# A transformer layer on eight cores: larger weight chunks in two projections, a fused last stage, a third probability buffer and contiguous small loads

## The chip, the cores and the metric

The kernel runs on one Trainium2 chip as one program on all 8 NeuronCores. No core talks to another. The cores sit on two dies (0 to 3 and 4 to 7). The metric is the device time in microseconds of the slowest core. Each core has five engines with in-order instruction streams: TensorE (PE; its weight loads are shown as PEld), VectorE (DVE), ScalarE (ACT), GpSimd (POOL) and SyncE (SP), which here only issues DMAs.

## The reference

```python
x = x + layernorm(attn(layernorm(x)))      # Wq, Wk, Wv, Wo, biases; 32 query heads, 4 KV heads, head size 128
x = x + layernorm(ffn(layernorm(x)))       # h @ W.T + b, plus a LoRA term of rank 8, 16, 32 or 64,
                                           # whose rank is picked per token by a gate (top 1 of 4)
```

The input x is (2, 4096, 4096) in float32, all weights are float32 and the attention is over the whole sequence of 4096. The layer norms are `(x - mean) / sqrt(var + 1e-5)`.

## The kernel before

Each core owns 1024 tokens of one batch entry (4 cores per entry) and computes K and V for all 4096 tokens of that entry itself. Activations lie feature-major: 32 blocks ("mb") of 128 features by 1024 tokens. Matmuls are bf16, and the float32 weights are cast on the chip by DVE. Stages are separated by `bar`, in which every engine waits for all semaphores. All orders and waits are written out by hand: `w(engine, semaphore, value)` is a wait that blocks everything behind it on that engine, `inc` counts a semaphore up. The stages, in order:

- `ph0` loads constants. The gate weights `gwt_l` (runs of 4 floats) and the LoRA weights `at_l` (runs of 64 floats) are loaded in rearranged form (L346, L347), then POOL casts them (L349, L350).
- `ph1_slice`, four times: load 1024 tokens, norm statistics, normalise, K and V projections with weight chunks of 4 blocks (`QCHUNK`, 256 KB), two buffers. `ph2` does the same for Q.
- `ph3` is attention, 32 heads by 32 key chunks, n = 0 to 1023. PE emits `pv_emit(n)` and then `score_emit(n + 2)`. `score_emit(n)` (L587, two matmuls) needs the exponentials of n-2, since there are two score areas in PSUM. ACT does two exponentials for each n (L617, L619) after score n (`sSC`) and after pv n-2 (`sPV`), whose buffer of `probs` they overwrite. `pv_emit(n)` (L599, eight matmuls) needs the exponentials of n. At the end of a head DVE normalises (L626, L628), and the next head's first pv waits for it.
- `ph35` transposes the attention output. `ph4a` is `wproj` with Wo, `ph4b` norm and residual, `ph5a` the gate, `ph5b` is `wproj` with the FFN weight and two LoRA matmuls per block (L687).
- `wproj`, for each of 32 output blocks mb and each of 8 chunks ch (it = 8·mb + ch): SP loads a 256 KB chunk into one of four `wbuf32` (L666) once the cast four chunks ago is done; DVE casts it into one of four `wbufbf` (L672) once the matmuls of chunk it-4 are done, where the code asks for chunk it-3 to be done (`em[it - 3]`); PE does 8 matmuls (L678). After the block ACT adds the bias (L697), DVE squares (L704), POOL casts (L713), PE sums both over the features (L717, L721), and POOL stores the block to `ysc` (L726). These four matmuls stand in PE's order ahead of the next block's, and L704 stands in DVE's order ahead of the next block's casts.
- `ph5c` ends the kernel. First loop, 32 blocks: SP loads `y_sb` (L903) and `inbuf` (L904), 512 KB each, up to two blocks ahead; DVE adds (L910), POOL multiplies (L913), DVE adds (L916), POOL stores the block to the scratch `x2sc` (L919). After a barrier the second loop, for 8 chunks of 128 tokens: SP loads 2 MB from `x2sc` into `x2col` (L927), 32 PE transposes (L936) with a DVE copy each (L941) into the only `oslab`, and POOL stores 2 MB in whole rows of `out` (L944). The copies of the next chunk wait for that store.

Of the kernel before, what the change touches and what calls it, by code (L numbers as in the profile page):

```python
# [77 lines left out]
ADR["x2col"] = ADR["D"] + 16384  # L78
ADR["oslab"] = ADR["D"] + 49152
# [3 lines left out]
ADR["nrm"] = ADR["F"] + 4096  # L83
# [17 lines left out]
class Builder:  # L101
# [10 lines left out]
    def declare(self, es):  # L112
# [7 lines left out]
        din("at_l", [NMB, 128, 64]); din("bt_l", [64, D]); din("gwt_l", [D, 4])  # L120
# [8 lines left out]
        t["x2sc"] = nc.dram_tensor("x2sc", [NMB, 128, TOK], F32, kind="Internal").ap()  # L129
# [25 lines left out]
        at("probs", [128, 2, TOK], BF16)  # L155
        at("nrm", [128, 1], F32)
        at("wbuf32", [128, 4, QCHUNK, 128], F32); at("wbufbf", [128, 4, QCHUNK, 128], BF16)
# [9 lines left out]
        at("x2col", [128, 2, NMB, 128], F32)  # L167
        at("oslab", [128, D], F32)
# [166 lines left out]
    def ph0(self, E):  # L335
        t, s = self.t, self.s
        q, g = E["sync"], E["gpsimd"]
        for dst, src in [("ident_bf", "ident_bf"), ("ident32", "ident32"),
                         ("ones128", "ones128"), ("onesrow32", "onesrow32"),
                         ("maskv", "maskv"), ("gb", "gb_r"), ("bq", "bq_r"),  # L340
                         ("bo", "bo_r"), ("bfb", "bf_r"), ("bk", "bk_r"),
                         ("bv", "bv_r")]:
            self.inc(q.dma_start(out=s[dst], in_=t[src]), "sLg", 16)
        gstage = s["oslab"][:, 0:NMB * 4].rearrange("p (c f) -> p c f", f=4)
        astage = s["oslab"][:, NMB * 4:NMB * 4 + NMB * 64].rearrange("p (c f) -> p c f", f=64)
# [3 lines left out]
        self.inc(g.tensor_copy(s["gwt_sb"], gstage), "sPOOL")  # L349
        self.inc(g.tensor_copy(s["at_sb"], astage), "sPOOL")  # L350
# [222 lines left out]
    def ph3(self, E):  # L573
# [19 lines left out]
        def pv_emit(n):  # L593
            h, kc = divmod(n, NKC)
            self.w(pe, "sEX", base["sEX"] + n + 1)
            if kc == 0 and h >= 1:
                self.w(pe, "sDVE", base["sDVE"] + 16 * h)
            for j in range(8):
                ins = pe.matmul(accv(j), s["probs"][:, n % 2, j * 128:(j + 1) * 128],  # L599
                                s["Vaug"][:, h % KVH, kc, 0:129],  # L600
                                start=(kc == 0 and j % 2 == 0), stop=(kc == NKC - 1),
                                skip_group_check=True)
            self.inc(ins, "sPV")
# [8 lines left out]
        for n in range(NTOT):  # L612
            h, kc = divmod(n, NKC)
            self.w(sc, "sSC", base["sSC"] + n + 1)
            if n >= 2:
                self.w(sc, "sPV", base["sPV"] + n - 1)
            sc.activation(s["probs"][:, n % 2, 0:512], scv[n % 2][:, 0, :],  # L617
                          AF.Exp, bias=s["negc"][:, 2 * h:2 * h + 1], scale=SCALE)
            self.inc(sc.activation(s["probs"][:, n % 2, 512:1024], scv[n % 2][:, 1, :],  # L619
                                   AF.Exp, bias=s["negc"][:, 2 * h + 1:2 * h + 2], scale=SCALE), "sEX")  # L620
# [29 lines left out]
    def wproj(self, E, wname, bias_name, extra_lora=False, rhs_name="XN"):  # L650
# [6 lines left out]
        for mb in range(NMB):  # L657
# [4 lines left out]
            for ch in range(NCH):  # L662
                it = mb * NCH + ch
                if it >= 4:
                    self.w(q, "sVV", cm[it - 4])
                wm.append(self.inc(q.dma_start(out=s["wbuf32"][:, it % 4, :, :],  # L666
                                     in_=wsrc[mb, :, ch * QCHUNK:(ch + 1) * QCHUNK, :]),
                                   self.wsem(it), 16))
                self.w(v, self.wsem(it), wm[it])
                if it >= 4:  # L670
                    self.w(v, "sPE2", em[it - 3])
                cm.append(self.inc(v.tensor_copy(s["wbufbf"][:, it % 4, :, :],  # L672
                                                 s["wbuf32"][:, it % 4, :, :]), "sVV"))
                self.w(pe, "sVV", cm[it])
                for kq in range(QCHUNK):
                    kb = ch * QCHUNK + kq
                    for half in range(2):
                        ne = self.inc(pe.matmul(ps[:, pbank + half, :],  # L678
                                        s["wbufbf"][:, it % 4, kq, :],
                                        s[rhs_name][:, kb, half * 512:(half + 1) * 512],  # L680
                                        start=(kb == 0),
                                        stop=(kb == NMB - 1 and not extra_lora),
                                        skip_group_check=True), "sPE2")
                em.append(ne)
# [144 lines left out]
    def ph5a(self, E):  # L829
# [3 lines left out]
        self.inc(q.dma_start(out=s["x2col"].rearrange("p a c f -> p (a c f)")[0:64, 0:D], in_=t["bt_l"]), "sLg", 16)  # L833
        self.w(g, "sLg", self.cnt["sLg"])
        self.inc(g.tensor_copy(s["bt"], s["x2col"].rearrange("p a c f -> p (a c f)")[0:64, 0:D]), "sPOOL")
# [56 lines left out]
    def ph5c(self, E):  # L892
# [5 lines left out]
        lm, sm = [], []  # L898
        for mb in range(NMB):
            if mb >= 2:  # L900
                self.w(q, "sDVE", base["sDVE"] + 2 * (mb - 1))
                self.w(q, self.ssem(mb), sm[mb - 2])
            self.inc(q.dma_start(out=s["y_sb"][:, mb % 2, :], in_=t["ysc"][mb]), self.fsem(mb), 16)  # L903
            lm.append(self.inc(q.dma_start(out=s["inbuf"][:, mb % 2, :], in_=t["x1sc"][mb]),  # L904
                               self.fsem(mb), 16))
            self.w(v, self.fsem(mb), lm[mb])
            if mb >= 2:
                self.w(v, self.ssem(mb), sm[mb - 2])
                self.w(v, "sPOOL", base["sPOOL"] + mb - 1)
# [12 lines left out]
        base2 = dict(self.cnt)  # L922
        cm, om = [], []
        for tc in range(8):
            if tc >= 2:
                self.w(q, "sPE", base2["sPE"] + 32 * (tc - 1))
            cm.append(self.inc(q.dma_start(out=s["x2col"][:, tc % 2, :, :],  # L927
                                 in_=t["x2sc"].rearrange("c p t -> p c t")[:, :, tc * 128:(tc + 1) * 128]),
                               self.xsem(tc), 16))
            self.w(pe, self.xsem(tc), cm[tc])  # L930
            for mb in range(NMB):
                it = tc * NMB + mb
                pb = it % 4
                if it >= 4:
                    self.w(pe, "sDVE", base2["sDVE"] + it - 3)
                self.inc(pe.transpose(ps[:, pb, 0:128], s["x2col"][:, tc % 2, mb, :],  # L936
                                      s["ident32"]), "sPE")
                self.w(v, "sPE", base2["sPE"] + it + 1)
                if mb == 0 and tc >= 1:
                    self.w(v, "sSg", om[tc - 1])  # L940
                self.inc(v.tensor_copy(s["oslab"][:, mb * 128:(mb + 1) * 128],  # L941
                                       ps[:, pb, 0:128]), "sDVE")
            self.w(g, "sDVE", base2["sDVE"] + (tc + 1) * NMB)
            om.append(self.inc(g.dma_start(out=t["out"][tc * 128:(tc + 1) * 128, :],  # L944
                                 in_=s["oslab"][:]), "sSg", 16))

# [11 lines left out]
def _prep_weights(inputs):  # L958
# [53 lines left out]
```

How the kernel before makes its waits and increments, by code:

```python
        def then_inc(self, sem, k):  # L92
            return self
# [111 lines left out]
    def inc(self, instr, sem, k=1):  # L205
        instr.then_inc(self.sems[sem], k)
        self.cnt[sem] += k
        return self.cnt[sem]
# [1 line left out]
    def w(self, eng, sem, val):  # L210
        eng.wait_ge(self.sems[sem], val)
```

## Time and profile before

| | before |
|---|---|
| time, median of 2 runs | 5755.23 us (5693.02 to 5817.44) |
| the profiled execution | 5731.11 us |
| its slowest core (4), span | 5729.6 us, mean granted TensorE clock 0.809 |
| its fastest core (3), span | 5620.1 us, mean granted TensorE clock 0.825 |
| PE busy / DVE busy / ACT busy / POOL busy, core 4 | 3605.5 / 1603.8 / 1599.0 / 744.3 us |
| DMA, mean over the span | 92 GB/s |

No engine is busy throughout: the stages have different limits, so the page's shares are averages over unlike stretches, and each edit has to be read in its own stage. All profile rows are of core 4, the slowest, unless another core is named.

### The profile page before, as it was taken

Reading aid. Unit: us, or ns where it says so; the run is one execution under the profiler, and the core shown is the slowest. Engines: PE = TensorE matmul, PEld = TensorE weight load, DVE = VectorE, ACT = ScalarE, POOL = GpSimd, SP = SyncE. Lnnn points to the kernel's source line nnn. Section 1 sums busy time; section 2 is a strip of 40 time slices with the busy share of each in tenths; the row PEclk is TensorE's granted clock in tenths of the full one; section 3 lists DMA queues with packets and bytes.
Section 4 is the critical chain, followed back from the end, with each engine's and each line's share of the span. In section 5 each row is a group of like instructions: output and inputs, shape, how many; then the busy total and the mean of one; then the engine's idle time right before and its main releaser. Section 6 shows DMA issues by size and latency. Waiting matters only on the chain.

```text
span 5729.6 us, 61435 instructions; the slowest of 8 cores (5620.1 to 5729.6 us)
## 1 busy us (share of the span) xinstructions
PE 3605.5 (63%) x19954; PEld 1651.0 (29%) x20332; DVE 1603.8 (28%) x3185; ACT 1599.0 (28%) x2385; POOL 744.3 (13%) x431
## 2 busy tenths in 40 slices
PE   2463718188996677777777778888722288888003
PEld 0221203033442344444444444333200133333002
DVE  4435262622223200000000004222255412121333
ACT  2020202101002588887888882000000000000000
POOL 2305060500000000000000000000033500000330
PEclk7786959598997799999999997999855688787556
DMA  4251605133452000000000001444354344343456
GB/s 130 71 164 44 191 12 178 45 114 115 144 148 63 1 1 1 1 1 1 1 1 1 1 1 60 141 135 144 110 205 168 118 118 123 111 121 101 179 207 201
DMA packets 248116, 526.46 MB, mean 92 GB/s; under 512 B 28481, under 2 KB 62402, under 8 KB 246722
## 3 DMA queue, kind: packets, MB, share of 16 engines
q1 hardware_dynamic: 228226, 438.61, 25.3%
q0 software_dynamic: 19584, 83.89, 4.1%
q8 instruction: 177, 2.90, 0.2%
q14 instruction: 129, 1.06, 0.1%
HBM read 438.52 MB, written 83.89 MB: 91 GB/s over the span
## 4 chain that ended last, share of the span: by engine, by line
PE 38%; DMA 17%; DVE 16%; ACT 15%; issue 7%; POOL 6%; DVEq 1%; ACTq 0%; SPq 0%; POOLq 0%; PEldq 0%
PE psmaster L678 18%; ACT probs L617 7%; DMA wbufF<-wq_l 6%; ACT probs L619 6%; PE psmaster L430 5%; PE psmaster L599 5%; DVE tsc L393 4%; PE psmaster L587 4%; DMA xfmb<-x_fm 4%; POOL XN L398 3%; DMA inbuf<-x1sc 2%; DVE QA L628 2%; DMA out<-oslab 1%; DVE y2bf L704 1%; DMA wbufF<-wk_l 1%
## 5 line engine op out<-in xcount | busy, mean ns | idle before, releaser
L599 PE MATMUL psmaster<-Vaug,probs 128*128 128x129 bf16 x8192 | 664.2, 227 | 425.0 <-ACT probs L619 210.2
L617 ACT ACTIVATE probs<-psmaster,negc 128x512 bf16<-128x512 f32 x1024 | 704.0, 687 | 292.0 <-PE psmaster L587 276.3
L599 PEld LDWEIGHTS psmaster<-Vaug,probs 128*128 128x128 bf16 x8192 | 511.0, 101 | 913.3 <-issue 913.3
L430 PE MATMUL psmaster<-XN,wbufFbf 128*128 128x512 bf16 x2004 | 455.3, 383 | 464.3 <-DVE wbufFbf L422 460.8
L619 ACT ACTIVATE probs<-psmaster,negc 128x512 bf16<-128x512 f32 x1024 | 697.3, 681 | 0.0
L587 PE MATMUL psmaster<-QA,K 128*128 128x512 bf16 x1843 | 594.0, 396 | 13.8 <-issue 2.7
L678 PE MATMUL psmaster<-XN,wbufbf 128*128 128x512 bf16 x2003 | 543.5, 439 | 11.7 <-DVE wbufbf L672 6.9
L713 POOL CAST ybf<-y_sb 128x1024 bf16<-128x1024 f32 x64 | 66.6, 1041 | 3608.8 <-ACT y_sb L697 3608.8
L678 PE MATMUL psmaster<-QA,wbufbf 128*128 128x512 bf16 x2005 | 469.5, 395 | 9.1 <-DVE wbufbf L672 5.2
L500 PE MATMUL psmaster<-XN,wbufFbf 128*128 128x512 bf16 x2007 | 448.0, 380 | 20.0 <-DVE wbufFbf L489 17.1
L398 POOL TENSOR_TENSOR XN<-tsc,r1b 128x1024 bf16<-128x1024 f32 x128 | 350.9, 2760 | 788.8 <-DVE tsc L393 788.8
L626 DVE RECIPROCAL nrm<-psmaster 128x1 f32<-128x1 f32 x256 | 43.0, 168 | 1393.5 <-PE psmaster L599 1370.3
L430 PEld LDWEIGHTS psmaster<-XN,wbufFbf 128*128 128x128 bf16 x2048 | 197.0, 98 | 726.8 <-issue 514.7
L672 DVE CAST wbufbf<-wbuf 128x512 bf16<-128x512 f32 x512 | 206.7, 423 | 604.7 <-PE psmaster L678 591.4
L678 PEld LDWEIGHTS psmaster<-XN,wbufbf 128*128 128x128 bf16 x2048 | 221.8, 110 | 339.6 <-issue 258.4
L393 DVE TENSOR_TENSOR tsc<-XN,m1b 128x1024 f32<-128x1024 bf16 x128 | 274.0, 2179 | 138.5 <-POOL XN L398 138.1
L678 PEld LDWEIGHTS psmaster<-QA,wbufbf 128*128 128x128 bf16 x2048 | 204.4, 101 | 274.8 <-issue 56.5
L500 PEld LDWEIGHTS psmaster<-XN,wbufFbf 128*128 128x128 bf16 x2048 | 196.4, 98 | 271.6 <-issue 54.9
L936 PE MATMUL psmaster<-ident,x2col 128*128 128x128 f32 x256 | 60.9, 376 | 339.2 <-DMA x2col<-x2sc 253.9
L697 ACT ACTIVATE y_sb<-psmaster,bfb 128x1024 f32<-128x1024 f32 x32 | 35.7, 1114 | 702.1 <-PE psmaster L687 702.1
L422 DVE CAST wbufFbf<-wbufF 128x512 bf16<-128x512 f32 x256 | 126.0, 493 | 361.8 <-PE psmaster L430 166.8
L439 ACT ACTIVATE K<-psmaster,bk 128x1024 bf16<-128x1024 f32 x16 | 17.8, 1114 | 731.1 <-PE psmaster L430 731.1
(127 smaller groups left out, 2534.9 us busy)
## 6 DMA issues: line engine op xcount, KB each, us to landing
xfmb<-x_fm SPq DMA_DIRECT2D x128, 512.0 KB, 6.0
wbufF<-wq_l SPq DMA_DIRECT2D x256, 256.0 KB, 2.8
wbuf<-wo_l SPq DMA_DIRECT2D x256, 256.0 KB, 3.2
wbuf<-wf_l SPq DMA_DIRECT2D x256, 256.0 KB, 3.2
wbufF<-wk_l SPq DMA_DIRECT2D x128, 256.0 KB, 2.9
wbufF<-wv_l SPq DMA_DIRECT2D x128, 256.0 KB, 2.9
ysc<-y_sb POOLq DMA_DIRECT2D x64, 512.0 KB, 4.2
y_sb<-ysc SPq DMA_DIRECT2D x64, 512.0 KB, 3.5
```

Source lines behind the costliest of these rows:

```text
L393: nv = self.inc(v.tensor_tensor(s["tsc1"][:, mb % 2, :], s["XN"][:, mb, :], s["m1b"], ALU.add), "sDVE")
L398: apm.append(self.inc(g.tensor_tensor(s["XN"][:, mb, :], s["tsc1"][:, mb % 2, :], s["r1b"], ALU.mult), "sPOOL"))
L422: cm.append(self.inc(v.tensor_copy(s["wbufFbf"][:, it % 2, :, :], s["wbufF32"][:, it % 2, :, :]), "sVV"))
L430: ins = pe.matmul(ps[:, pbank + half, :], s["wbufFbf"][:, it % 2, kq, :], s["XN"][:, kb, half * 512:(half + 1) * 512], start=(kb == 0), st ...
L500: ins = pe.matmul(ps[:, pbank + half, :], s["wbufFbf"][:, it % 2, kq, :], s["XN"][:, kb, half * 512:(half + 1) * 512], start=(kb == 0), st ...
L587: ins = pe.matmul(scv[n % 2][:, half, :], s["K"][:, h % KVH, kc * 128:(kc + 1) * 128], s["QA"][:, h, half * 512:(half + 1) * 512], start=T ...
L599: ins = pe.matmul(accv(j), s["probs"][:, n % 2, j * 128:(j + 1) * 128], s["Vaug"][:, h % KVH, kc, 0:129], start=(kc == 0 and j % 2 == 0), ...
L617: sc.activation(s["probs"][:, n % 2, 0:512], scv[n % 2][:, 0, :], AF.Exp, bias=s["negc"][:, 2 * h:2 * h + 1], scale=SCALE)
L619: self.inc(sc.activation(s["probs"][:, n % 2, 512:1024], scv[n % 2][:, 1, :], AF.Exp, bias=s["negc"][:, 2 * h + 1:2 * h + 2], scale=SCALE) ...
L628: self.inc(v.tensor_scalar(s["QA"][:, h, j * 128:(j + 1) * 128], accv(j)[:, 0:128], s["nrm"], None, ALU.mult), "sDVE", 2)
L672: cm.append(self.inc(v.tensor_copy(s["wbufbf"][:, it % 4, :, :], s["wbuf32"][:, it % 4, :, :]), "sVV"))
L678: ne = self.inc(pe.matmul(ps[:, pbank + half, :], s["wbufbf"][:, it % 4, kq, :], s[rhs_name][:, kb, half * 512:(half + 1) * 512], start=(k ...
```

## The change

Four things change.

1. `ph0`: `gwt_l` and `at_l` are laid out by the host so that each partition's data is one contiguous run; they are staged in `inbuf` and `tsc`.
2. `ph3`: `probs` has three buffers instead of two. ACT waits for pv n-3 instead of n-2.
3. `wproj` (both projections): chunks of 8 blocks (512 KB), two buffers each for `wbuf32` and `wbufbf`; 4 chunks and 16 matmuls per chunk. The load waits for the cast two chunks ago; the cast waits for `em[it - 1]`, the last matmul of the chunk just before.
4. `ph5c`: one loop. There is no `x2sc`, no second loop and no barrier between them. After L916 PE transposes the block's 8 pieces in two groups of four into 8 PSUM banks, DVE copies each group (128x512) into one of two `ostage`, and SP issues eight stores of 64 KB each into `out`, in runs of 512 bytes. SP waits for the second copy of a block ahead of its stores, and these stand in SP's order ahead of the loads of the next block.

```diff
@@ ph0
-        self.inc(q.dma_start(out=gstage, in_=t["gwt_l"].rearrange("(c p) f -> p c f", p=128)), "sLg", 16)
-        self.inc(q.dma_start(out=astage, in_=t["at_l"].rearrange("c p f -> p c f")), "sLg", 16)
+        self.inc(q.dma_start(out=gstage, in_=t["gwt_l"]), "sLg", 16)
+        self.inc(q.dma_start(out=astage, in_=t["at_l"]), "sLg", 16)
@@ ph3
-            if n >= 2:
-                self.w(sc, "sPV", base["sPV"] + n - 1)
-            sc.activation(s["probs"][:, n % 2, 0:512], scv[n % 2][:, 0, :],
+            if n >= 3:
+                self.w(sc, "sPV", base["sPV"] + n - 2)
+            sc.activation(s["probs"][:, n % 3, 0:512], scv[n % 2][:, 0, :],
@@ wproj
-            for ch in range(NCH):
-                it = mb * NCH + ch
-                if it >= 4:
-                    self.w(q, "sVV", cm[it - 4])
-                wm.append(self.inc(q.dma_start(out=s["wbuf32"][:, it % 4, :, :],
-                                     in_=wsrc[mb, :, ch * QCHUNK:(ch + 1) * QCHUNK, :]),
+            for ch in range(4):
+                it = mb * 4 + ch
+                if it >= 2:
+                    self.w(q, "sVV", cm[it - 2])
+                wm.append(self.inc(q.dma_start(out=s["wbuf32"][:, it % 2, :, :],
+                                     in_=wsrc[mb, :, ch * 8:(ch + 1) * 8, :]),
                                    self.wsem(it), 16))
                 self.w(v, self.wsem(it), wm[it])
-                if it >= 4:
-                    self.w(v, "sPE2", em[it - 3])
+                if it >= 2:
+                    self.w(v, "sPE2", em[it - 1])
-                for kq in range(QCHUNK):
-                    kb = ch * QCHUNK + kq
+                for kq in range(8):
+                    kb = ch * 8 + kq
@@ ph5c
         for mb in range(NMB):
             if mb >= 2:
-                self.w(q, "sDVE", base["sDVE"] + 2 * (mb - 1))
-                self.w(q, self.ssem(mb), sm[mb - 2])
+                self.w(q, "sDVE", base["sDVE"] + 4 * (mb - 1))
...
-            self.w(g, "sDVE", nv)
-            sm.append(self.inc(g.dma_start(out=t["x2sc"][mb], in_=s["tsc"][:, mb % 2, :]),
-                               self.ssem(mb), 16))
-        self.bar(E)
...
+            self.w(pe, "sDVE", nv)
+            for grp in range(2):
+                if tpn >= 8:
+                    self.w(pe, "sDVE", base["sDVE"] + 4 * (mb - 1) + 2 + grp + 1)
+                for tc4 in range(4):
+                    tc = grp * 4 + tc4
+                    self.inc(pe.transpose(ps[:, grp * 4 + tc4, 0:128],
+                                          s["tsc"][:, mb % 2, tc * 128:(tc + 1) * 128],
+                                          s["ident32"]), "sPE")
+                    tpn += 1
+                self.w(v, "sPE", base["sPE"] + 8 * mb + (grp + 1) * 4)
+                if mb >= 2 and grp == 0:
+                    self.w(v, self.xsem(mb), om[mb - 2])
+                self.inc(v.tensor_copy(s["ostage"][:, mb % 2, grp * 4:(grp + 1) * 4, :],
+                                       ps[:, grp * 4:grp * 4 + 4, 0:128]), "sDVE")
+            nv = self.cnt["sDVE"]
+            self.w(q, "sDVE", nv)
+            for tc in range(8):
+                ins = q.dma_start(out=t["out"][tc * 128:(tc + 1) * 128, mb * 128:(mb + 1) * 128],
+                                  in_=s["ostage"][:, mb % 2, tc, :])
+                self.inc(ins, self.xsem(mb), 16)
+            om.append(self.cnt[self.xsem(mb)])
```

## Rows read from the trace of the kernel before

**Rows 1.** Windows by stage: PE, PEld, DVE, ACT, POOL busy (count); clock, DMA share, GB/s.

```profile
2000.00:2040.00 40.00, 27.49 (x252) 15.77 (x256) 4.15 (x16) 31.07 (x52) 0.00 (x0) 0.91 0.01 2
3523.00:4142.00 619.00, 502.90 (x2134) 213.28 (x2176) 146.27 (x297) 35.66 (x32) 54.63 (x64) 0.94 0.45 136
4573.00:5298.00 725.00, 612.03 (x2195) 236.22 (x2240) 142.31 (x290) 35.66 (x32) 54.44 (x64) 0.79 0.41 116
5322.00:5729.60 407.60, 60.87 (x256) 42.20 (x256) 136.63 (x321) 0.00 (x0) 97.77 (x72) 0.56 0.59 206
```

**Rows 2.** Line L678 of cores 4 and 6, FFN projection: duration ns min/median/max, first to last.

```profile
L678 PE MATMUL psmaster<-XN,wbufbf x2003: 379/435/634, 4577.4 to 5288.4; 128*128 128x512 bf16 x183
L678 PE MATMUL psmaster<-XN,wbufbf x2048: 379/379/634, 4576.0 to 5210.3; 128*128 128x512 bf16 x187
```

**Rows 3.** Timeline across one block's end in the Wo projection: start, length, instruction.

```profile
3528.30 4.04 PE L678 MATMUL psmaster<-QA,wbufbf 128*128 128x512 bf16 x9 [5.17 <-DVE wbufbf L672]
3547.93 13.99 PE L678 MATMUL psmaster<-QA,wbufbf 128*128 128x512 bf16 x63
3637.39 1.11 ACT L697 ACTIVATE y_sb<-psmaster,bo 128x1024 f32<-128x1024 f32 x1 [18.55 <-PE psmaster L678]
3638.68 1.28 DVE L704 SCALAR_TENSOR_TENSOR y2bf<-psmaster,bo,y_sb 128x1024 bf16<-128x1024 f32 x1 [6.19 <-ACT y_sb L697]
3640.21 0.59 PE L717 MATMUL psmaster<-ybf,ones 128*1 128x512 bf16 x2 [3.08 <-DVE y2bf L704]
3641.40 13.76 PE L678 MATMUL psmaster<-QA,wbufbf 128*128 128x512 bf16 x62 [0.16 <-issue]
```

**Rows 4.** Groups by line, whole span: busy us, mean ns, idle before and its releasers.

```profile
L672 DVE CAST wbufbf<-wbuf 128x512 bf16<-128x512 f32 x512 | 206.7, 423 | 604.7 <-PE psmaster L678 591.4 <-DMA wbuf<-wf_l 8.7 <-DMA wbuf<-wo_l 4.6
L798 DVE CAST ybf<-tsc 128x1024 bf16<-128x1024 f32 x32 | 22.2, 694 | 3.3
L617 ACT ACTIVATE probs<-psmaster,negc 128x512 bf16<-128x512 f32 x1024 | 704.0, 687 | 292.0 <-PE psmaster L587 276.3 <-issue 3.8
L760 DVE COPY m_bc<-psmaster 128x1024 f32<-128x1024 f32 x3 | 3.7, 1224 | 22.2 <-PE psmaster L756 22.2
L941 DVE COPY oslab<-psmaster 128x128 f32<-128x128 f32 x256 | 57.7, 288 | 108.1 <-DMA out<-oslab 86.6 <-PE psmaster L936 18.8
```

**Rows 5.** Timeline of the first K projection, where a cast came late.

```profile
236.01 0.43 DVE L422 CAST wbufFbf<-wbufF 128x512 bf16<-128x512 f32 x1 [2.61 <-DMA wbufF<-wk_l]
236.59 3.61 PE L430 MATMUL psmaster<-XN,wbufFbf 128*128 128x512 bf16 x15 [0.33 <-DVE wbufFbf L422]
```

**Rows 6.** Timeline of the last stage: two blocks of its first loop, then four transposes.

```profile
5444.25 1.23 DVE L910 TENSOR_TENSOR tsc<-y_sb,m_bc 128x1024 f32<-128x1024 f32 x1 [2.42 <-DMA inbuf<-x1sc]
5445.41 0.32 SPq L903 DMA_DIRECT2D y_sb<-ysc  x1
5445.63 2.33 POOL L913 TENSOR_TENSOR y_sb<-tsc,r_bc 128x1024 f32<-128x1024 f32 x1 [2.67 <-DVE tsc L910]
5448.06 1.23 DVE L916 TENSOR_TENSOR tsc<-y_sb,inbuf 128x1024 f32<-128x1024 f32 x1 [2.59 <-POOL y_sb L913]
5450.99 1.23 DVE L910 TENSOR_TENSOR tsc<-y_sb,m_bc 128x1024 f32<-128x1024 f32 x1 [1.70 <-DMA inbuf<-x1sc]
...
5581.73 0.68 PE L936 MATMUL psmaster<-ident,x2col 128*128 128x128 f32 x4 [1.62 <-DMA x2col<-x2sc]
```

**Rows 7.** Line L904, 512 KB loads: issue ns min/median/max; landing us min/median/max.

```profile
L904 SPq DMA_DIRECT2D inbuf<-x1sc x32: 427/433/833, 5323.2 to 5544.8; - x32
DMA to landing us min/median/max: 4.3/4.7/8.2
```

**Rows 8.** DMA issues of the page: queue, count, KB each, median us to landing.

```profile
x2col<-x2sc SPq DMA_DIRECT2D x8, 2048.0 KB, 15.9
```

**Rows 9.** SP's first issues (timeline), and the last load of ph0 in the chain.

```profile
1.53 0.42 SPq L343 DMA_DIRECT2D ident<-ident  x1
2.00 0.42 SPq L343 DMA_DIRECT2D ones<-ones  x1
...
6.41 10.90 DMA oslab<-at_l
```

**Rows 10.** Timeline of attention: ACT and PE around one step.

```profile
2004.39 0.61 PE L599 MATMUL psmaster<-Vaug,probs 128*128 128x129 bf16 x8
2004.43 0.69 ACT L617 ACTIVATE probs<-psmaster,negc 128x512 bf16<-128x512 f32 x1 [0.18 <-PE psmaster L587]
2004.84 0.59 PE L587 MATMUL psmaster<-QA,K 128*128 128x512 bf16 x2
```

More of the change, by code:

```diff
@@ L77 @@
 ADR["mxg"] = ADR["D"] + 10496
-ADR["x2col"] = ADR["D"] + 16384
-ADR["oslab"] = ADR["D"] + 49152
+ADR["btstage"] = ADR["D"] + 16384
+ADR["ostage"] = ADR["D"]
 ADR["wbufF32"] = ADR["F"]; ADR["wbufFbf"] = ADR["F"] + 4096
@@ L82 @@
 ADR["probs"] = ADR["F"]
-ADR["nrm"] = ADR["F"] + 4096
+ADR["nrm"] = ADR["F"] + 6144
 _SBUF_BASE = 17024
@@ L119, in declare @@
         din("wk_l", [KVMB, 128, NMB, 128]); din("wv_l", [KVMB, 128, NMB, 128])
-        din("at_l", [NMB, 128, 64]); din("bt_l", [64, D]); din("gwt_l", [D, 4])
+        din("at_l", [128, NMB * 64]); din("bt_l", [64, D]); din("gwt_l", [128, NMB * 4])
         din("bq_r", [128, NMB]); din("bo_r", [128, NMB]); din("bf_r", [128, NMB])
@@ L166, in declare @@
         at("mxg", [128, 8, 1], F32)
-        at("x2col", [128, 2, NMB, 128], F32)
-        at("oslab", [128, D], F32)
+        at("ostage", [128, 2, 8, 128], F32); at("btstage", [64, D], F32)
         at("gwt_sb", [128, NMB, 4], BF16); at("at_sb", [128, NMB, 64], BF16)
@@ L343, in ph0 @@
             self.inc(q.dma_start(out=s[dst], in_=t[src]), "sLg", 16)
[L344 to L347 removed]
+        gstage = s["inbuf"].rearrange("p a f -> p (a f)")[:, 0:NMB * 4]
+        astage = s["tsc"].rearrange("p a f -> p (a f)")[:, 0:NMB * 64]
+        self.inc(q.dma_start(out=gstage, in_=t["gwt_l"]), "sLg", 16)
+        self.inc(q.dma_start(out=astage, in_=t["at_l"]), "sLg", 16)
         self.w(g, "sLg", self.cnt["sLg"])
[L349 to L350 removed]
+        self.inc(g.tensor_copy(s["gwt_sb"].rearrange("p c f -> p (c f)"), gstage), "sPOOL")
+        self.inc(g.tensor_copy(s["at_sb"].rearrange("p c f -> p (c f)"), astage), "sPOOL")
     def ph1_slice(self, E, ss):
@@ L598, in pv_emit @@
             for j in range(8):
-                ins = pe.matmul(accv(j), s["probs"][:, n % 2, j * 128:(j + 1) * 128],
+                ins = pe.matmul(accv(j), s["probs"][:, n % 3, j * 128:(j + 1) * 128],
                                 s["Vaug"][:, h % KVH, kc, 0:129],
@@ L832, in ph5a @@
         base = dict(self.cnt)
-        self.inc(q.dma_start(out=s["x2col"].rearrange("p a c f -> p (a c f)")[0:64, 0:D], in_=t["bt_l"]), "sLg", 16)
+        self.inc(q.dma_start(out=s["btstage"], in_=t["bt_l"]), "sLg", 16)
         self.w(g, "sLg", self.cnt["sLg"])
-        self.inc(g.tensor_copy(s["bt"], s["x2col"].rearrange("p a c f -> p (a c f)")[0:64, 0:D]), "sPOOL")
+        self.inc(g.tensor_copy(s["bt"], s["btstage"]), "sPOOL")
         for kb in range(NMB):
@@ L917, in ph5c @@
                                           s["inbuf"][:, mb % 2, :], ALU.add), "sDVE")
-            self.w(g, "sDVE", nv)
-            sm.append(self.inc(g.dma_start(out=t["x2sc"][mb], in_=s["tsc"][:, mb % 2, :]),
-                               self.ssem(mb), 16))
-        self.bar(E)
[L922 to L945, printed above, removed]
```

32 lines of the change are left out of this document (17 added, 15 removed).

## The prediction

> **What bounds the kernel now.** I read the spans of the cores first, then windows cut at the stages, then the groups by line, and last the timeline inside each stage that an edit touches. The windows [rows 1] give what each edit can reach: 619 us for the Wo projection, 725 us for the FFN projection and 407.6 us for the last stage, on the slowest core. In both projections PE sets the pace: it is busy 503 of 619 us and 612 of 725 us, and DVE's casts wait for PE, not PE for them: of 604.7 us that DVE idled ahead of its casts, 591.4 were released by L678 [rows 4]. So the casts are hidden today, and the weight loads are too (13.3 us of waits). What PE does not hide is the end of each block: 3.08 us of idle, which are ACT's 1.11, DVE's 1.28 and the hops between [rows 3]. The last stage moves 206 GB/s and no engine is busy half of the time; its first loop waits for loads, its second for the stores of `oslab` (86.6 us, L941) [rows 1, 4, 6]. In attention ACT is the bound: 31.07 of 40 us busy [rows 1].
>
> **Edit 1, contiguous small loads.** `at_l`, 1 MB in runs of 256 bytes, takes 10.90 us after SP got to it [rows 9], and everything waits for it. The same megabyte as two 512 KB loads in long runs is there 5.58 us after the first issue (5445.41 to 5450.99) [rows 6]. So -5.3 us; between 0 and -8.
>
> **Edit 2, third probability buffer.** The exponentials of n need score n, and PE emits score n behind pv n-2 in its one in-order stream. Whoever has waited for score n has therefore already waited for pv n-2. The wait that is relaxed (pv n-2 to pv n-3) never comes last. The rows agree: ACT's 0.18 us of idle ends with the score matmul L587, and of 292.0 us ahead of L617, 276.3 are put down to L587, none to L599 [rows 4, 10]. The stall at a head's end is of the same kind: pv waits for DVE, and the next score stands behind it. Cost and gain: 0, and nothing needs to hide it.
>
> **Edit 3, the projections.** The important thing is the index. Before, a cast had to wait for matmuls that were three chunks back. Now the cast of chunk it waits for the last matmul of chunk it-1, while PE needs that cast for its very next matmul. Two buffers are there, but the wait lets only one be used: matmuls, cast and matmuls are in series. The price of one such stall, against back-to-back matmuls:
>
> - PE's pace is (13.99 - 0.38) / 63 = 0.216 us a matmul (a block of 64, one of them not recorded) [rows 3], while one takes 0.379 us to its end [rows 2]: 0.163 us of overlap is lost at each stop.
> - PE's end to the start of the next engine: 3640.21 - 3.08 = 3637.13 to ACT's 3637.39 is 0.26 us [rows 3]; other hops are 0.15 (DVE to POOL) and 0.10 (POOL to DVE) [rows 6]. I take 0.15, bounds 0.10 and 0.26.
> - The cast of 128x1024 float32 to bf16 (L798) is 0.694 us [rows 4]; it replaces two of 0.423.
> - Cast's end to PE: 236.44 to 236.59 is 0.15 us [rows 5]; bounds 0.10 and 0.25, the latter from L704's end (3639.96) to L717 (3640.21) [rows 3].
>
> That is 0.163 + 0.15 + 0.694 + 0.15 = 1.16 us, from 1.06 to 1.37. How many? The first chunk of a block is free: its cast stands behind L704 and runs beside the statistics matmuls, which keep PE from the end of L704 (3639.96) to the next block's start (3641.40), 1.44 us against 0.694 + 0.15 [rows 3]. If that cover were gone it would cost 64 more stalls, 74 us. Three chunks in a block remain, less one at each stage's beginning (the second chunk has a free buffer): 2 x (32 x 3 - 1) = 190. 190 x 1.16 = **+220 us** (201 to 260).
>
> The weight loads: SP issues chunk it when cast it-2 is done, and cast it can start two rounds of 16 matmuls and one cast later, 2 x 3.62 + 0.69 + 3 x 0.15 = 8.4 us with 3.62 = 15 x 0.216 + 0.379. A 512 KB load lands in 4.7 us, at worst 8.2 [rows 7]. Hidden; if it were not, each microsecond late would cost up to 190 us. The first load of each stage is twice as long: +3 us for both, at most 9 (two whole landings).
>
> **Edit 4, the last stage.** The order on SP decides. Before, loads ran up to two blocks ahead. Now the loads of block mb+1 stand behind a wait for the last copy of block mb and behind eight store issues. So one block is one serial chain:
>
> - two loads, first issue to first add: 5.58 us [rows 6]; bounds 4.6 (the first load's issue of 0.32 + the second's shortest landing of 4.3) and 8.5 (0.32 + 8.2) [rows 6, 7].
> - L910, L913, L916: 5444.25 to 5449.29, 5.04 us [rows 6].
> - four transposes 0.68 us [rows 6], then two copies of 128x512 float32 from PSUM. The trace has 0.288 for 128 columns and 1.224 for 1024 [rows 4]; by the line between them 0.69 each. The second group's transposes run beside the first copy. With two hops of 0.15: 2.36 us (2.2 to 2.5).
> - DVE to SP 0.15 us, then eight issues. An issue of this very shape (128 partitions by 512 bytes, `ident`) took 0.42 us and the next came 0.47 us after it [rows 9]: 8 x 0.47 = 3.76 us (3.4 to 4.0, the latter if the stores move at the rate of `x2col`, 2048 KB in runs of 512 bytes in 15.9 us, 512 KB in 4.0 [rows 8]).
>
> Sum 16.9 us a block, 541 us for 32, and 3 us for the last stores to land (at most a 512 KB load's 4.3 [rows 7]): 544 against 407.6 [rows 1], **+136 us**. The low bounds (4.6 + 5.04 + 2.2 + 0.1 + 3.4 = 15.3) give +85, the high ones (8.5 + 5.04 + 2.5 + 0.3 + 4.0 = 20.3) +245. The removed 16 MB written and read again saves traffic, and one barrier goes, but the stage was fast because its transfers overlapped, and this overlap is what is given up. Nothing else can run there: it is the last stage.
>
> The Trainium skill, page "DMA: Bandwidth & Descriptors", section "Rules for kernel authors", speaks against this edit too: it wants many small transfers joined, since at 64 KB and below most of the time is overhead. Its table in "Bandwidth" has 0.95 us of engine time for 64 KB; were the eight stores to take that one after the other, 7.6 us, the stage would be 123 us longer than my sum. No row of the kernel before shows a run of eight such stores.
>
> **The sum.** 5731.1 (the profiled execution) - 5.3 + 0 + 220 + 3 + 136 = **6085 us**. The profiled execution lies 24 us under the median of 5755, well within the spread of the two runs. Against the median, 6085 is +5.7%. Changes of less than 2% could not be told from none here, given that the runs of before differ by 124 us.
>
> **The rivals.**
>
> *The clock recovers (6008 us).* In the FFN projection core 4's matmuls have a median of 435 ns at a granted clock of 0.79, core 6 of the same die 379 ns; the one needs 711.0 us from first to last, the other 634.3 [rows 1, 2]. With a stop after every 16 matmuls PE works less densely, and the slow cores could go at core 6's pace: 6085 - 77. Against it: core 4 is not slow in the Wo projection, which is as dense (0.94) [rows 1].
> The Trainium skill, "TensorE: Matmul & The Clock Gate", Part 1, describes a peak-current limiter that takes a die to 13/16 of the clock when three of its cores run dense matmuls; by that rule a less dense stage could be freed of it. The trace agrees only in part, as two cores of one die show it and core 6 does not.
>
> *The clock falls (6226 us).* After the idle at a block's end PE sometimes starts on the lower level, 1.2 GHz: (4.04 - 0.63) / 8 = 0.426 us a matmul after 5.17 us of idle [rows 3]. If the added stops made each block's first 16 matmuls slow, it would cost 64 x 16 x 0.21 = 215 us, of which about 74 are there already: a granted 0.94 over 619 us is some 74 us at half speed, 37 lost, in each projection. So +141. Were all 4096 slow, +860. Against it: attention leaves PE idle after every few matmuls (busy 27.49 of 40 us) at 0.91, a stretch that holds a head's end too, so stops of this length alone don't lower it [rows 1].
>
> *Stores drain behind the issues (6213 us).* If the 512 KB of stores flow only after their issue, the loads queued behind them come 4.0 us later, 32 x 4.0 = +128.
>
> *The third buffer pays (5793 us, the other side: no change that can be measured).* If ACT's 292 us of idle ahead of L617 [rows 4] were the wait for pv n-2 and the new buffer took it all away, 6085 - 292 = 5793, within 2% of 5755. It decides from about 215 us of it on (6085 down to 5870). Against it stands the order of PE's stream, above.
>
> **How the numbers follow.** Forecast 0.52 (its own range 6020 to 6160), clock recovers 0.15, stores drain late 0.14, clock falls 0.12 (0.02 of it all matmuls), third buffer pays 0.03, others 0.04. The range must hold 8 in 10 and takes in the first four but the worst case of the clock: from 5960 (a recovered clock together with part of the low bounds, +201 and +85) to 6250 (the high bounds 260 and 245, with the 3 and -5, would give 6234). Slower by over 2%, above 5870: all but the third buffer and a part of the others, 0.95; within 2%: 0.04; faster: 0.01.
>
> **What would show it.** In the profile after: PE's idle ahead of L678 put down to L672, about 190 times 1 us; DVE's cast at 0.69 us, 256 times; both projections longer by about 110 us each; in attention ACT's idle the same as before; in the last stage one period of about 17 us with DVE waiting for `inbuf`, and SP waiting for DVE's copy. Wrong would be: casts that run beside matmuls, loads of the next block that are issued before a block's copies, a window of attention shorter than before by over 10 us, or a granted clock in the projections that differs by over 0.1.

## The result and the profile after

| | before | after |
|---|---|---|
| time, median | 5706.31 us (10 runs, 5675.69 to 5934.35) | 6124.22 us (12 runs, 6012.88 to 6470.22) |
| ratio after / before | | 1.0565, 95% interval 1.051 to 1.0619 |
| the profiled execution | 5731.11 us | 6046.51 us |
| its slowest core, span | core 4, 5729.6 us | core 2, 6044.8 us |
| PE / DVE / ACT / POOL busy | 3605.5 / 1603.8 / 1599.0 / 744.3 us | 3591.3 / 1556.7 / 1606.3 / 738.8 us |

The medians include executions in which the cores of one die or both ran at a lower granted clock and took longer, as both kernels have them (up to 6470 us here); the ratios leave them out, and the others of the changed kernel lie at 6013 to 6047 us.

Every engine's busy time is smaller than before or, for ACT, within 0.5% of it, and yet the kernel is 5.7% slower: what was added is waiting. The windows cut at the stages show where. The columns are as in [rows 1]: busy time and count of PE, PEld, DVE, ACT and POOL, then granted clock (as a share of TensorE's full clock), DMA share and GB/s.

```profile
3526.00:4252.00 726.00, 518.08 (x2135) 207.14 (x2177) 131.12 (x169) 35.62 (x32) 62.92 (x64) 0.95 0.36 116
4687.00:5466.00 779.00, 577.45 (x2195) 218.29 (x2240) 127.19 (x161) 35.62 (x32) 62.92 (x64) 0.88 0.34 108
5491.00:6044.80 553.80, 62.06 (x256) 50.17 (x256) 123.11 (x129) 0.00 (x0) 74.80 (x32) 0.50 0.28 91
```

The Wo projection, the FFN projection and the last stage answer to the last three of [rows 1], 619, 725 and 407.6 us. The last stage moves 91 GB/s where it moved 206.

The groups by line tell what PE and DVE wait for (columns as in [rows 4]):

```profile
L678 PE MATMUL psmaster<-XN,wbufbf 128*128 128x512 bf16 x2003 | 516.7, 413 | 102.5 <-DVE wbufbf L672 98.4 <-issue 1.8
L678 PE MATMUL psmaster<-QA,wbufbf 128*128 128x512 bf16 x2005 | 485.3, 396 | 101.2 <-DVE wbufbf L672 98.5 <-issue 1.6
L672 DVE CAST wbufbf<-wbuf 128x1024 bf16<-128x1024 f32 x256 | 176.9, 691 | 873.7 <-PE psmaster L678 864.0 <-DMA wbuf<-wo_l 4.9 <-DMA wbuf<-wf_l 4.7
L910 DVE TENSOR_TENSOR tsc<-y_sb,m_bc 128x1024 f32<-128x1024 f32 x32 | 39.2, 1225 | 290.6 <-DMA inbuf<-x1sc 290.6
```

PE's idle ahead of L678 is now 98.4 and 98.5 us of waiting for the cast, while the cast waits for PE: each waits for the other in turn. The timeline of the Wo projection shows one round of that (start, length, engine, line, in brackets the idle before and who ended it):

```profile
3714.76 0.69 DVE L672 CAST wbufbf<-wbuf 128x1024 bf16<-128x1024 f32 x1 [4.35 <-PE psmaster L678]
3715.60 3.61 PE L678 MATMUL psmaster<-QA,wbufbf 128*128 128x512 bf16 x16 [0.95 <-DVE wbufbf L672]
3719.32 0.69 DVE L672 CAST wbufbf<-wbuf 128x1024 bf16<-128x1024 f32 x1 [3.87 <-PE psmaster L678]
3720.16 3.61 PE L678 MATMUL psmaster<-QA,wbufbf 128*128 128x512 bf16 x16 [0.95 <-DVE wbufbf L672]
```

PE ends at 3719.21 (3715.60 + 3.61), the cast starts 0.11 us later, takes 0.69, and PE goes on 0.15 us after its end. The first chunk of a block is free: its cast (3709.73 in the trace) runs beside the statistics matmuls.

One block of the last stage, whole:

```profile
5699.80 0.38 SPq L903 DMA_DIRECT2D y_sb<-ysc  x1
...
5705.16 1.23 DVE L910 TENSOR_TENSOR tsc<-y_sb,m_bc 128x1024 f32<-128x1024 f32 x1 [9.20 <-DMA inbuf<-x1sc]
...
5708.98 1.23 DVE L916 TENSOR_TENSOR tsc<-y_sb,inbuf 128x1024 f32<-128x1024 f32 x1 [2.58 <-POOL y_sb L913]
...
5710.45 1.94 PE L924 MATMUL psmaster<-ident,tsc 128*128 128x128 f32 x8 [15.28 <-DVE tsc L916]
5711.72 1.48 DVE L931 COPY ostage<-psmaster 128x512 f32<-128x512 f32 x2 [1.51 <-PE psmaster L924]
5713.26 3.66 SPq L936 DMA_DIRECT2D out<-ostage  x8
5717.02 0.38 SPq L903 DMA_DIRECT2D y_sb<-ysc  x1
```

From one load to the next 17.22 us pass (5699.80 to 5717.02), and none of the steps shown overlaps with one of another block.

### The profile page after: what moved, and what is told of

Its sections match the earlier page's. It is cut to its first block, busy times and chain, and to the rows that moved or that the text cites. A ratio compares the mean times of both kernels' runs of the same rounds, so it can differ in the third digit from the quotient of the medians.

```text
span 6044.8 us, 59512 instructions; the slowest of 8 cores (5982.2 to 6044.8 us)
## 1 busy us (share of the span) xinstructions
PE 3591.3 (59%) x19954; PEld 1629.0 (27%) x20332; DVE 1556.7 (26%) x2737; ACT 1606.3 (27%) x2385; POOL 738.8 (12%) x391
## 4 chain that ended last, share of the span: by engine, by line
PE 36%; DVE 18%; DMA 15%; ACT 15%; issue 7%; POOL 6%; SPq 2%; DVEq 1%; ACTq 0%; POOLq 0%; PEldq 0%
PE psmaster L678 17%; ACT probs L617 7%; ACT probs L619 6%; PE psmaster L430 6%; DMA wbufF<-wq_l 6%; PE psmaster L599 4%; DVE tsc L393 3%; DMA xfmb<-x_fm 3%; DMA inbuf<-x1sc 3%; POOL XN L398 3%; PE psmaster L587 3%; DVE wbufbf L672 2%; SPq L936 2%; DVE QA L628 2%; DVE y2bf L704 1%
## 5 line engine op out<-in xcount | busy, mean ns | idle before, releaser
L599 PE MATMUL psmaster<-Vaug,probs 128*128 128x129 bf16 x8192 | 664.0, 227 | 421.6 <-ACT probs L619 215.1
L617 ACT ACTIVATE probs<-psmaster,negc 128x512 bf16<-128x512 f32 x1024 | 703.6, 687 | 280.4 <-PE psmaster L587 262.1
L599 PEld LDWEIGHTS psmaster<-Vaug,probs 128*128 128x128 bf16 x8192 | 510.7, 101 | 909.5 <-issue 909.5
L587 PE MATMUL psmaster<-QA,K 128*128 128x512 bf16 x1843 | 593.2, 396 | 14.0 <-issue 2.9
L678 PE MATMUL psmaster<-XN,wbufbf 128*128 128x512 bf16 x2003 | 516.7, 413 | 102.5 <-DVE wbufbf L672 98.4
L678 PE MATMUL psmaster<-QA,wbufbf 128*128 128x512 bf16 x2005 | 485.3, 396 | 101.2 <-DVE wbufbf L672 98.5
L672 DVE CAST wbufbf<-wbuf 128x1024 bf16<-128x1024 f32 x256 | 176.9, 691 | 873.7 <-PE psmaster L678 864.0
L924 PE MATMUL psmaster<-ident,tsc 128*128 128x128 f32 x256 | 62.1, 423 | 487.7 <-DVE tsc L916 487.7
L678 PEld LDWEIGHTS psmaster<-XN,wbufbf 128*128 128x128 bf16 x2048 | 204.7, 104 | 419.4 <-issue 270.1
L678 PEld LDWEIGHTS psmaster<-QA,wbufbf 128*128 128x128 bf16 x2048 | 198.1, 101 | 387.9 <-issue 192.4
L697 ACT ACTIVATE y_sb<-psmaster,bo 128x1024 f32<-128x1024 f32 x32 | 35.6, 1113 | 734.5 <-PE psmaster L678 734.5
```

Of the source, the lines that this page charges most:

```text
L587: ins = pe.matmul(scv[n % 2][:, half, :], s["K"][:, h % KVH, kc * 128:(kc + 1) * 128], s["QA"][:, h, half * 512:(half + 1) * 512], start=T ...
L599: ins = pe.matmul(accv(j), s["probs"][:, n % 3, j * 128:(j + 1) * 128], s["Vaug"][:, h % KVH, kc, 0:129], start=(kc == 0 and j % 2 == 0), ...
L617: sc.activation(s["probs"][:, n % 3, 0:512], scv[n % 2][:, 0, :], AF.Exp, bias=s["negc"][:, 2 * h:2 * h + 1], scale=SCALE)
L672: cm.append(self.inc(v.tensor_copy(s["wbufbf"][:, it % 2, :, :], s["wbuf32"][:, it % 2, :, :]), "sVV"))
L678: ne = self.inc(pe.matmul(ps[:, pbank + half, :], s["wbufbf"][:, it % 2, kq, :], s[rhs_name][:, kb, half * 512:(half + 1) * 512], start=(k ...
```

## The experiments

All edits but those of e5 and e6 are against the changed kernel. A stage's length is given from the first to the last start of one of its instructions.

### e1: the cast waits for the chunk before the last

```diff
                 if it >= 2:
-                    self.w(v, "sPE2", em[it - 1])
+                    self.w(v, "sPE2", em[it - 2])
```

> The changed kernel with one index turned back: the cast of chunk it waits for the matmuls of chunk it-2 (em[it - 2]) instead of it-1, so that both buffers are used. Chunk size, buffers and all else as in the changed kernel. Theory (the stops after each chunk, 1.16 us x 190, are the loss of the two projections): PE's idle ahead of L678 falls from 102.5 and 101.2 us to under 10 each, the Wo projection from 707 us (first to last L678) to about 602, and the time from about 6015 to about 5805 (ratio to before 1.02). Rival (the larger chunks themselves, 512 KB loads that come late, are the loss): the idle moves from DVE's cast to the load and the projections stay over 680 us. Rival (clock): with PE dense again the FFN projection slows to a granted clock under 0.85 on some cores, and less than 150 us come back.

Measured: ratio to the kernel before 1.0205 (1.0146 to 1.0263), against 1.0565 with the wait as changed. The stages of cores 0 and 4, first to last L678 (duration ns min/median/max, first to last start):

```profile
L678 PE MATMUL psmaster<-QA,wbufbf x2048: 379/379/634, 3539.9 to 4142.3; 128*128 128x512 bf16 x187
L678 PE MATMUL psmaster<-XN,wbufbf x2048: 379/379/634, 4590.6 to 5225.1; 128*128 128x512 bf16 x187
...
L678 PE MATMUL psmaster<-XN,wbufbf x2003: 379/437/634, 4593.2 to 5321.0; 128*128 128x512 bf16 x183
```

The Wo projection takes 602.4 us and the FFN projection on core 0 634.5, the values of before (600.7, and 634.3 on core 6 [rows 2]), with the 512 KB chunks and the two buffers left in. PE's idle that ends with a cast is down to 5.9 and 8.6 us on that core. So neither the larger chunks nor the later loads cost anything, and they win nothing either: one index costs 3.6% of the whole time (1.0565 against 1.0205, two intervals that lie well apart). The third row is core 4, whose matmuls in the FFN projection have a median of 437 ns (727.8 us), as core 4 had 435 before [rows 2]; the reading above rests on core 0 and on the ratio.

### e2: the last stage's loads two blocks ahead

```diff
-            if mb >= 2:
-                self.w(q, "sDVE", base["sDVE"] + 4 * (mb - 1))
-            self.inc(q.dma_start(out=s["y_sb"][:, mb % 2, :], in_=t["ysc"][mb]), ...
+            if mb == 0:
+                ...                    # loads of blocks 0 and 1
...
+            if mb + 2 < NMB:
+                self.w(q, "sDVE", nv - 2)          # L916 of block mb is done
+                ...                                # loads of block mb + 2
             self.w(q, "sDVE", nv)
             for tc in range(8):                    # the eight stores
```

> The changed kernel with only the last stage's order on SP changed: the first two blocks' loads ahead of the loop, then the loads of block mb+2 once L916 of block mb is done, ahead of the eight stores of block mb. Theory (the serial chain of load, arithmetic, copy, store issue is the loss; fusing itself is good): the period falls from 17.3 us to about 7.5 to 9 us a block (DVE and POOL chain 5.0 + PE and copies 2.4), the stage from 547 to 240 to 290 us, shorter than the 408 us of before, and the time from 6015 to about 5730. Rival (stores in runs of 512 bytes take too long in the DMA engines): the period stays over 12 us and DVE still waits for inbuf, now behind the stores.

Measured: ratio to before 1.0101 (0.9982 to 1.022), so that with the stops of the projections still in it the whole can't be told from before; span of the slowest core 5733.1 us. One period of the timeline:

```profile
5600.30 1.22 DVE L910 TENSOR_TENSOR tsc<-y_sb,m_bc 128x1024 f32<-128x1024 f32 x1
...
5604.10 1.23 DVE L916 TENSOR_TENSOR tsc<-y_sb,inbuf 128x1024 f32<-128x1024 f32 x1 [2.58 <-POOL y_sb L913]
...
5606.84 1.48 DVE L931 COPY ostage<-psmaster 128x512 f32<-128x512 f32 x2 [1.51 <-PE psmaster L924]
5608.24 1.22 DVE L910 TENSOR_TENSOR tsc<-y_sb,m_bc 128x1024 f32<-128x1024 f32 x1
5608.39 3.89 SPq L941 DMA_DIRECT2D out<-ostage  x8
```

7.94 us instead of 17.2, and L910 has no idle ahead of it: the period is now DVE's, POOL's and PE's chain within a block. From its first load to the end the stage takes 265.2 us (5467.9 to 5733.1), against 553.1 in the changed kernel and 407.6 us for both loops before [rows 1]. Fusing was right, and what spoiled it is where two loads stand in SP's stream and the copy that they wait for. The rival, that stores in runs of 512 bytes hold up the DMA engines, falls: the stage moves 189 GB/s here.

### e8: loads and stores swapped, both still late

```diff
             self.w(q, "sDVE", nv)
+            if mb + 1 < NMB:
+                ...                                # the two loads of block mb + 1
             for tc in range(8):                    # the eight stores of block mb
```

> The changed kernel with only the order of two groups of DMA issues on SP swapped: after the second copy of block mb, first the two loads of block mb+1, then the eight stores of block mb. The loads are still as late as the copy. Theory (the eight issues are a term of the serial period by their issue time, 3.7 us, and the stores' data costs nothing more): the period falls from 17.3 us to about 13.6 us, the stage by 118 us, from 547 to about 430. Rival (stores and loads share the DMA engines, so that the data costs as much wherever it stands): the load pair takes longer by as much as was saved and the period stays over 16 us.

Measured, in one execution of 5934.26 us: from the first to the last L910 433.2 us for 31 periods, 13.97 us each, 3.2 less than the changed kernel's 17.2 (533.0 / 31). In the timeline the load pair takes 5.83 to 6.04 us here, from SP's issue at 5605.23 to L910 at 5611.06 and from 5619.16 to 5625.20, while the changed kernel's takes 5.36 in the block shown above; over all blocks the medians are 5.84 and 5.22:

```profile
5605.23 0.33 SPq L937 DMA_DIRECT2D y_sb<-ysc  x1
5605.60 0.43 SPq L938 DMA_DIRECT2D inbuf<-x1sc  x1
5606.07 3.96 SPq L941 DMA_DIRECT2D out<-ostage  x8
5611.06 1.23 DVE L910 TENSOR_TENSOR tsc<-y_sb,m_bc 128x1024 f32<-128x1024 f32 x1 [5.89 <-DMA inbuf<-x1sc]
```

So of the 3.76 us that the stores stood in the period 3.2 come back: that was issue time on SP. Their data, now moving beside the loads, makes these 0.5 to 0.7 us longer. The expectation of 13.6 us was 0.4 short.

### e3: the cast in two halves

```diff
-                cm.append(self.inc(v.tensor_copy(s["wbufbf"][:, it % 2, :, :],
-                                                 s["wbuf32"][:, it % 2, :, :]), "sVV"))
-                self.w(pe, "sVV", cm[it])
+                c1 = self.inc(v.tensor_copy(s["wbufbf"][:, it % 2, 0:4, :],
+                                            s["wbuf32"][:, it % 2, 0:4, :]), "sVV")
+                cm.append(self.inc(v.tensor_copy(s["wbufbf"][:, it % 2, 4:8, :],
+                                                 s["wbuf32"][:, it % 2, 4:8, :]), "sVV"))
+                self.w(pe, "sVV", c1)
                 for kq in range(8):
+                    if kq == 4:
+                        self.w(pe, "sVV", cm[it])
```

> The changed kernel with each 128x1024 weight cast made in two casts of 128x512, and PE waiting for the second only ahead of its matmuls 9 to 16. The wait for the last matmul of the chunk before stays. Theory (the length of the cast is part of the stop): PE's idle at a stop falls from 0.95 us to 0.95 - 0.69 + 0.43 = 0.68 us, about 51 us over 190 stops, 25 in each projection (707 to 682 in the Wo projection). Rival (the stop is set by the waits and the clock, whatever the cast's length): the projections stay within 5 us of 707.

Measured, in one execution, in the timeline of the Wo projection (core 1):

```profile
3719.26 0.43 DVE L672 CAST wbufbf<-wbuf 128x512 bf16<-128x512 f32 x1 [4.26 <-PE psmaster L682]
3719.60 0.42 DVE L674 CAST wbufbf<-wbuf 128x512 bf16<-128x512 f32 x1
3719.83 3.61 PE L682 MATMUL psmaster<-QA,wbufbf 128*128 128x512 bf16 x16 [0.68 <-DVE wbufbf L672]
```

The idle at a stop is 0.68 us, as worked out, and the Wo projection takes 683.2 us (core 2, 3532.9 to 4216.1) against 707.2 on the same core of the changed kernel; over all cores it is 674 to 685 against 706 to 707. So the stop is hops plus the cast that PE needs first, and it shrinks with that cast. In the FFN projection the gain did not come: the cores took 752 to 795 us there, more than the 738 to 765 of the changed kernel, and cores 2 and 3 show matmuls with a median of 437 ns, but the cores with a median of 379 took 752 to 758 us too. With that the whole took 6067.78 us, no less than the changed kernel. That stage's clock is taken up below.

### e4: two probability buffers

```diff
-            if n >= 3:
-                self.w(sc, "sPV", base["sPV"] + n - 2)
-            sc.activation(s["probs"][:, n % 3, 0:512], ...
+            if n >= 2:
+                self.w(sc, "sPV", base["sPV"] + n - 1)
+            sc.activation(s["probs"][:, n % 2, 0:512], ...
```

> The changed kernel with attention's probability buffers back at two and the wait at pv n-2. Theory (the third buffer does nothing, since PE emits score n behind pv n-2): the window of attention stays at 1545 us within 5 us, ACT's idle ahead of L617 within 15 us of 280. Rival (it pays): attention gets longer by over 20 us and ACT's idle grows by as much.

The rows of line L617, core 4, of the changed kernel (three buffers) and then of e4 (two; one execution, 6038.13 us): duration ns min/median/max, first to last start, and the idle ahead by who ended it (us, times).

```profile
L617 ACT ACTIVATE probs<-psmaster,negc x1024: 687/687/689, 1923.8 to 3464.5; 128x512 bf16<-128x512 f32 x171
...
  PE psmaster L587: 291.3, 332
```

```profile
L617 ACT ACTIVATE probs<-psmaster,negc x1024: 686/687/690, 1938.8 to 3484.3; 128x512 bf16<-128x512 f32 x171
...
  PE psmaster L587: 307.4, 397
  issue: 3.4, 18
```

1540.7 us with three buffers, 1545.5 with two; core by core the difference is 1.6 to 6.2 us. In both ACT waits for the score matmul. The third buffer is worth about 4 us, 4.8 on this core, and not 292.

### e5 and e6: the order of PE's stream

Both against the kernel before; e6 has the third buffer and the wait for pv n-3 as well.

```diff
         for n in range(NTOT):
-            pv_emit(n)
             if n + 2 < NTOT:
                 score_emit(n + 2)
+            pv_emit(n)
```

> The kernel before with one swap in attention: PE emits score n+2 ahead of pv n, instead of behind it. Two probability buffers. Theory (two exponentials wait for the pair score and pv of two steps back, whichever order these have): with two buffers exp n+2 still waits for pv n, so ACT's idle stays: first to last L617 1545 us within 30.

> The kernel before with the same swap (score n+2 ahead of pv n) and three probability buffers. Theory (the third buffer is idle only because PE's order puts score n+2 behind pv n): now the third buffer is what lets ACT start, so the steady idle goes and about one more step per head is covered: ACT's idle ahead of L617 falls from 307 us to about 125, first to last L617 from 1545 to 1370 to 1400 us, the time from 5690 to about 5530 (ratio 0.97). Rival (a head's end, where DVE keeps pv waiting for 5.8 us, or the pace of PE sets the stage): less than 30 us come back.

Line L617 on core 0 of e5 (one execution, 5649.68 us) and then of e6 (in e5 the one wait for L587 is the first):

```profile
L617 ACT ACTIVATE probs<-psmaster,negc x1024: 687/687/691, 1935.8 to 3456.6; 128x512 bf16<-128x512 f32 x171
...
  PE psmaster L599: 218.5, 115
  PE psmaster L587: 31.7, 1
```

```profile
L617 ACT ACTIVATE probs<-psmaster,negc x1024: 687/847/848, 1934.4 to 3330.4; 128x512 bf16<-128x512 f32 x171
...
  PE psmaster L587: 234.5, 81
```

With two buffers the swap brings 24 us (1520.8 us), within the 30 that were expected, and ACT now waits for L599, the pv matmuls: the wait on the buffer has become the last one. With three buffers that wait is gone and the stage takes 1396.0 us, 149 less than before. The ratio of e6 to the kernel before is 0.9752 (0.9736 to 0.9768). So the third buffer is worth 125 us in the order of e6 and 5 us in the order of the change. The stage's length came out as expected, its idle did not: 234.5 us stay where I expected 125. At the pace of 1.16 us a step (2002.81 to 2003.97 in its timeline) 1024 steps are 1188 us, and the other 208 us are 6.5 us for each of 32 heads. So what the swap took away is the steady idle within a head; that it also covers one more step at a head's end, as I had it, is not borne out.

### e7: the three repairs together

The edits of e1 and e2 and the swap of e6, on the changed kernel.

> The changed kernel with three repairs together: em[it - 2] in the projections, the last stage's loads two blocks ahead, and score n+2 ahead of pv n in attention, with the third probability buffer that the change brought. If the parts add: 6015 - 206 (e1) - 282 (e2) - about 150 (attention) = about 5375 to 5400, ratio to before about 0.945. If the denser PE brings a lower granted clock in the FFN projection, up to 80 us of it are lost.

Measured: ratio to the kernel before 0.9505 (0.949 to 0.9521), median 5395.16 us, lowest 5389.19 us, as expected. It beats both kernels. The gain over before comes from two places, which e2 and e6 showed one by one: the fused last stage (265 us against 407.6) and attention (1396 against 1545). The larger weight chunks add nothing to it: e1 has the projections at the time of before.

## Why the prediction was right

The forecast was 6085 us, 5.7% over the median of before as then known; the measured ratio is 1.0565. The mechanisms of edits 2, 3 and 4 were right, as the experiments show; edit 1, with its 5 us, was not tested by itself. That the two percentages agree so well is in part luck: the 5755 us was the median of two executions, 5693 and 5817. The forecast rise is 354 us; the lowest times of the two kernels, 5675.69 and 6012.88, lie 337 apart, and 354 would be 6.2% of the first. The steps as measured below (-5.6, -4, +211, +1.3, +145) come to 348.

Against the profiled execution's own time, 6046.5 us, the sum is 39 us high, and that is what is left of misses with both signs. Between the slowest cores (before, core 4; after, core 2) the FFN projection got longer by 53.6 us and not by 110, a miss of 57, and the Wo projection by 106.5, a miss of 4. Against them, the last stage got 9 us longer than forecast, and the rest lies outside the three stages. The Wo projection starts 3.8 us later (3532.1 against 3528.3) where edits 1 and 2 had won some 10: its start differs by 46 to 48 us between the cores of one execution, and no run shows why. And the stretch between the projections is 4.9 us longer. The steps in detail:

- **Small loads**, -5.3 predicted: the first cast on DVE starts at 18.38 us instead of 23.99, -5.6.
- **Third buffer**, 0 predicted: about -4 us (e4; 4.8 on core 4). The mechanism, PE's order, is shown by e5 and e6. "Never comes last" was a little too strong, or the wait costs something even so: on all cores of e4, with two buffers, 18 to 21 of ACT's starts have an idle, 3.4 to 4.7 us in all, for which the profile shows no releaser, and with three buffers there is none of that kind. Which of the two it is, no run shows.
- **The stops in the projections**, 1.16 us times 190 = +220 predicted. In the Wo projection 707.2 - 600.7 = 106.5 us, in the FFN projection 739.1 - 634.3 = 104.8 us between cores at the shorter of the stage's two lengths (after, core 4; before, core 6), 211 together or 1.11 us a stop (over all cores the Wo projection went from 601 to 605 us to 706 to 707). The idle is 0.95 us where the working had 0.15 + 0.694 + 0.15 = 0.99: PE to DVE is 0.11, the low end of the hop. Number, place and hidden first chunk were as said, and e1 takes it all back.
- **The last stage**, +136 predicted (544 against 407.6). Measured 553.1 from its first load (5491.7), +145. The period is 17.2 instead of 16.9 us. The load pair is shorter than its term (5.36 in the block shown, 5.22 in the median, against 5.58), the eight issues and the step to the next load are just 3.76, and the term that was mis-sized is transposes and copies: from the end of L916 (5710.21) to the end of the second copy (5713.20) 2.99 us against 2.36. I had taken four transposes at 0.68 us from [rows 6]. The window around those four (first of the two, kernel before) has a granted clock of 1.00, the level of 2.4 GHz: PE had done 32 transposes in a row just before (5572.44 to 5580.11). In the new loop PE does eight in 17 us, and around them (second, changed kernel) the granted clock is 0.50, the level of 1.2 GHz, and eight take 1.94 us:

```profile
5581.70:5582.50 0.80, 0.68 (x4) 0.51 (x4) 0.00 (x0) 0.00 (x0) 0.00 (x0) 1.00 0.01 2
```

```profile
5710.00:5713.00 3.00, 1.94 (x8) 1.57 (x8) 1.39 (x3) 0.00 (x0) 0.00 (x0) 0.50 0.00 0
```

  From PE's start to the first copy 1.27 us pass (5710.45 to 5711.72) where the working had 0.68 + 0.15: 0.44 of the 0.63 us. The other 0.2 are the hop from L916 to PE, 0.24 instead of 0.15, and the two copies, 1.48 instead of 1.38. The price had to be taken at the clock that the new loop would have.
- **Weight loads hidden**: DVE waited 4.9 and 4.7 us for them, the first two loads of each projection and no other; before it waited 4.6 and 8.7 [rows 4]. The first loads (+3 predicted) cost 1.3: from SP's first issue to the first cast 4.08 and 3.95 us, before 3.65 and 3.05.

**The rivals.** *Stores drain behind the issues*: refuted by e2 and e8; the data costs 0.5 to 0.7 us a block beside the loads. The Trainium skill, "DMA: Bandwidth & Descriptors", section "Rules for kernel authors", has transfers under 64 KB as mostly overhead. These stores are of exactly 64 KB, and what they cost here is SP's time, 0.47 us for each; the 123 us that the page's table would have added did not come. *The third buffer pays*: refuted as the change stands, and confirmed for another order. *The clock falls*: refuted. The window of the Wo projection has 0.95 granted, before 0.94, and that of the FFN projection 0.88, before 0.79. *The clock recovers*: in part it did, and this is 51 of the 57 us above. Before, core 4 spent 711.0 us in the FFN projection, 77 more than core 6; after, the slowest core 2 spent 764.6, 26 more than core 4. These 51 us came back in this pair of executions; without them the sum would have been 12 us too low and not 39 too high. But the stops are not shown to be the reason. In e5 and e6, whose projections are as dense as those of before, all eight cores took 634 us in that stage; in e1, equally dense, cores 4 and 5 took 727 us and the others 633 to 636; in e3, with stops, it was 752 to 795 us. The same stage has either clock in kernels of either kind. What decides it was not found. One thing the profiled executions have in common: the slower cores come as neighbours, 4 and 5 before and in e1, 2 and 3 in the changed kernel and in e3, and 2 and 3 with 6 and 7 in that of e7 (716 to 727 us, the others 635 to 636).
The Trainium skill, "TensorE: Matmul & The Clock Gate", Part 1, has the limiter take a whole die at once; here two cores of a die had 437 ns while its other two had 379 (e1), and none of eight dense cores had it in e5 and e6. So if that limiter is what slowed them, it did not take the whole die by this trace, and density alone did not bring it.

## What to carry to other kernels

When a change alters a buffer ring, read the index in the wait, not the number of buffers: two buffers with a wait for the chunk just before are one buffer, and here cost 3.6% of the whole kernel. A wait matters only where it can come last (this one was worth 4 us while it could not, 125 when it could), so look through the issuing engine's in-order stream: an extra buffer is idle until the order in front of it lets that wait be the last, and loads placed behind a store's wait on one DMA queue are no longer prefetches, however many buffers they have. Price an operation at the clock of the stretch it will stand in, not of the one it comes from.

## What the runs showed of the hardware

- An exchange between PE and DVE costs little but adds up: 0.11 us from a matmul's end to the cast, 0.15 us from the cast's end to the next matmul, in each of the rounds shown.
- SP needs 0.47 us for each 64 KB store (eight in 3.76 us), and they land in 1.5 to 2.1 us, median 1.7: the writes in runs of 512 bytes keep up with that rate. Beside the two loads (e8) the median is 3.7 us.
- Eight float32 transposes of 128x128 take 1.94 us at a granted clock of 0.50.
- The records of the 128x512 exponentials grow from 687 to 847 ns while ACT goes on without idle (e6, over the pairs from 2028.32 to 2040.89), and yet one pair follows the other after 1.16 us (2002.81 to 2003.97 in its trace), as before where there was no idle between (2005.87 to 2007.04): the pace is the same, so the length of the record is not the cost of the instruction.
